# Causal attention with a fixed matmul order, halved value products and part of the row maxima taken as s0 + relu(s1 - s0)

**Profile.** One profiled execution on the slowest core, in us unless ns is written; L12 is line 12 of the kernel. 1 busy time (PEld: TensorE's weight loads), 2 busy tenths in 40 slices (PEclk: granted clock), 3 DMA queues, 4 the chain that ended last, 5 costly groups with the idle time before them and its releaser, 6 DMA issues. The chain is left out here.

```text
span 1508.4 us, 27417 instructions
## 1 busy us (share of the span) xinstructions
PE 1316.8 (87%) x9558; PEld 596.6 (40%) x9558; DVE 1272.9 (84%) x2268; ACT 998.8 (66%) x1316; POOL 324.4 (22%) x574
## 2 busy tenths in 40 slices
PE   4776999999999999999999986999767767689987
PEld 2454223232232332323322212766633334377754
DVE  6896999999999999999999933799868999665668
ACT  3452355888888888888888886666358665356642
POOL 3220000110102111020110202323100177300475
PEclk9897688999999999999999998999979889899999
DMA  6887312141423404242043024596372155686776
GB/s 206 269 257 219 57 33 45 20 81 29 83 46 41 85 7 79 46 79 49 11 76 74 12 48 116 169 315 198 136 232 86 56 171 184 215 253 205 229 227 194
DMA packets 158521, 186.16 MB, mean 123 GB/s; under 512 B 18228, under 2 KB 134708, under 8 KB 157364
## 3 DMA queue, kind: packets, MB, share of 16 engines
q1 hardware_dynamic: 135384, 151.45, 37.6%
q0 software_dynamic: 6144, 16.79, 3.6%
q10 hardware_dynamic: 16864, 16.26, 3.1%
HBM read 100.81 MB, written 83.36 MB: 122 GB/s over the span
## 5 line engine op out<-in xcount | busy, mean ns | idle before, releaser
L1334 DVE TENSOR_REDUCE att_m_part<-att_mx 128x1 f32<-128x512 f32 (+3 forms) x1152 | 680.8, 653 | 30.1 <-PE att_mx L1402 14.2
L1364 ACT ACTIVATE att_prob<-att_score,late_score_scale 128x1024 f32<-128x1024 f32 (+3 forms) x640 | 595.1, 986 | 167.2 <-PE att_score L1441 165.1
L1402 PE MATMUL att_mx<-early_kop,early_qop 48*128 48x512 f16 (+3 forms) x1280 | 354.6, 367 | 22.8 <-DVE att_m_part L1334 5.6
L1424 PE MATMUL att_pv<-att_prob,early_v 128*32 128x512 f32 (+3 forms) x2560 | 305.6, 550 | 2.0 <-POOL att_prob L1301 2.0
L1441 PE MATMUL att_score<-early_qop,early_kop 50*128 50x512 f16 (+3 forms) x1280 | 253.4, 358 | 10.3 <-ACT att_prob L1364 9.3
L1301 POOL TENSOR_SCALAR_AFFINE_SELECT att_prob<-att_prob 128x256 f32<-128x256 f32 x256 | 102.7, 406 | 671.4 <-ACT att_prob L1364 670.6
L1402 PEld LDWEIGHTS att_mx<-early_kop,early_qop 48*128 48x128 f16 x1280 | 98.5, 94 | 374.4 <-DVE att_m_part L1334 347.0
L2241 PE MATMUL rwkv_prod<-rwkv_xm,late_mixT 128*128 128x512 f32 x192 | 100.3, 675 | 37.1 <-ACT rwkv_kvr L2195 27.4
L1441 PEld LDWEIGHTS att_score<-early_qop,early_kop 50*128 50x128 f16 x1280 | 72.1, 94 | 72.5 <-ACT att_prob L1364 56.4
L1990 POOL DMA_INDIRECT rows<-rwkv_xs,routing_slot_i x64 | 69.6, 1087 | 112.2 <-DVE routing_slot_i L2082 93.0
L2462 POOL DMA_INDIRECT moe_yg<-results,routing_slot_i x64 | 64.6, 1009 | 128.6 <-issue 126.1
(11 more groups left out here) (264 smaller groups left out, 1752.9 us busy)
## 6 DMA issues: line engine op xcount, KB each, us to landing
va<-qkv_v SPq DMA_DIRECT2D x8, 1024.0 KB, 6.7
early_v<-va SPq DMA_DIRECT2D x8, 1024.0 KB, 7.5
moe_xt<-rows SPq DMA_DIRECT2D x30, 256.0 KB, 3.7
rows<-att_zeros SPq DMA_DIRECT2D x8, 928.0 KB, 6.5
early_kop<-qk SPq DMA_DIRECT2D x48, 128.0 KB, 4.4
routing_xp<-parts SPq DMA_DIRECT2D x24, 256.0 KB, 3.7
results<-moe_y ACTq DMA_DIRECT2D x24, 256.0 KB, 2.9
results<-blend_x ACTq DMA_DIRECT2D x22, 256.0 KB, 2.7
```

The lines of the kernel that those rows point to most:

```text
L1334: nc.vector.tensor_reduce(cells[:, sides[0]:sides[-1] + 1, some], mx[:, banks[0]:banks[-1] + 1, 0:len(hps) * w].rearrange("p a (h w) -> p ...
L1364: nc.scalar.activation(prob[:, r % (PROBS * HP), :, n0:], score[:, r % 2, :, n0:], ACT.Exp, scale=late_weights.score_scale[:, 0:1])\
L1402: op = nc.tensor.matmul(bank[:, n * w:(n + 1) * w], qop[rows, slot, t, hp, i * P:(i + 1) * P], kop[rows, slot, hp, c * GT:c * GT + w], sta ...
L1424: op = nc.tensor.matmul(pv[at, n0:], v[:, slot, j, at], prob[:, (st * HP + h // 2) % (PROBS * HP), h % 2, n0:], start=(j == 0), stop=(j == ...
```

**Starting point.**

- median of 3 runs: 1507.15 us (1505.18 to 1508.22)
- the profiled execution, its own time: 1510.13 us
- its span: 1508.4 us
- PE busy: 1316.8 us, 87% of the span
- DVE busy: 1272.9 us, 84%
- ACT busy: 998.8 us, 66%
- POOL busy: 324.4 us, 22%
- L1334, reductions to row maxima (DVE): 680.8 us in 1152
- L1364, exponentials (ACT): 595.1 us in 640
- L1424, value products (PE): 305.6 us in 2560
- attention, roughly: 165 to 930 us
- 190 to 880 us, windows summed: DVE busy: 660 us of 690
- 190 to 880 us, windows summed: ACT busy: 559 us of 690 (65 in the first 100 us, then 83 to 84 in each)

**Reference program.**

```python
def attn(x, w_qkv, w_out):                    # B, T, C = 2, 2048, 256; H = 16 heads of D = 16
    q, k, v = split(x @ w_qkv)                # to heads, q and k rotated
    att = einsum('bhtd,bhsd->bhts', q, k) / sqrt(D)
    att = where(causal_mask, -inf, att)
    att = softmax(att, axis=-1)
    o = einsum('bhts,bhsd->bhtd', att, v)
    return merge_heads(o) @ w_out

xn = layernorm(x)
x = x + attn(xn) + ffn(xn)                    # ffn with binarized weights
xn = layernorm(x)
x = x + rwkv(xn) + moe(xn)                    # recurrence; 8 experts, top 2, and a shared one
```

**Patch.**

- The order of PE (and with it of ACT) is no longer computed but written down as strings of letters: M a maxima entry, O a new difference (`over`), S a score, V a product. There is one string for the first passes, one repeated in the middle and one for the last.
- A product over all 512 queries with 0 < j <= 4t is cut into two pieces of 256 queries: 24 in each pass, 192 in all.
- In 56 places (query block 2 of pass 0 and block 3 of passes 0 to 5, 8 in each), each for two sides, 112 in all, the maxima of key chunks 0 and 1 are taken together. PE computes s1 - s0 into a score buffer, as q x k1 + q x (-k0); ACT takes its Relu into a new SBUF buffer `over` (7 deep); PE computes s0 into a maxima bank as before; DVE adds the two and takes the running maximum in one `tensor_tensor_reduce`. The chunk of s1 alone is no longer computed or reduced.
- POOL writes -k0 (`k_minus`) once for each pass. Score buffers are counted by a common `ring` of scores and differences. The store of query block 3 moves to the next pass on the DMA queue.

```diff
+FIRST_PASSES = (
+    "MMMMMMMMMMMMMMMMMMMMMMMMMMMMMMMMMSMMSMSMMOMSMMOSMMMMSOMMSMVVMMSOMMOMMOMMOMMOMMOMSMMMOOMOMOMMVSMMOMMS"
...
+EACH_PASS = (
+    "VSMMSMVSMSMMSVMSMMSMVMMSVMSMMSMVMSMMSVVMSMMVVMMSSMVVMMSVMSMVSMMVSMMSVMSMMVVMMSSMVVMSMMSVSMMSMSVMSSMM"
...
+LAST_PASSES = (
+    "MMSMMSMSVMSMSMMSMVMSMMSVSMMMSMVVMMSMVMMSSVMMVVMMSSMVVMSMVVMSMMVSMMSMVMSMVMSMVMSMSMVVSMMSMVMSMMSVVSSM"
...
     PROBS = 8
-    HELD = 3
     BANKS = 3
     LATE = QB - 1
+    PAIRED = [(0, LATE - 1)] + [(it, LATE) for it in range(NIT - 2)]
+    OVERS = 7
     def width(t, i, c):
         return GT if c < t else (i + 1) * P
-    def chunks(t):
+    def chunks(t, in_pairs=False):
         whole = [(i, tuple(range(HP)), t) for i in range(TG) if HP * width(t, i, t) <= GT]
-        rest = [(i, (hp,), c) for i in range(TG) for c in range(t + 1) for hp in range(HP)
-                if c < t or HP * width(t, i, t) > GT]
+        if in_pairs:
+            rest = [(i, (hp,), c) for i in range(TG) for hp in range(HP) for c in (0, *range(2, t + 1))
+                    if c < t or HP * width(t, i, t) > GT]
+        else:
+            rest = [(i, (hp,), c) for i in range(TG) for c in range(t + 1) for hp in range(HP)
+                    if c < t or HP * width(t, i, t) > GT]
         return [("max", t, *item, (a,)) for item in whole + rest for a in range(2)]
-    def with_turn(t, turned):
-        own = chunks(t)
-        return own[:6] + [("turn", turned)] + own[6:]
-
-    late = with_turn(LATE, LATE - 1)
-    early = [e for t in range(LATE) for e in with_turn(t, (t - 1) % QB)]
-    entries = [(0, e) for e in early if e != ("turn", LATE)]
-    for it in range(NIT):
-        entries += [(it, e) for e in late]
-        entries += [(it, e) if e == ("turn", LATE) else (it + 1, e) for e in early if it + 1 < NIT or e == ("turn", LATE)]
+    def paired(it, e):
+        return e[0] == "max" and e[4] == 0 and (it, e[1]) in PAIRED
+    def with_turn(it, t):
+        own = [(it, e) for e in chunks(t, (it, t) in PAIRED)]
+        return own[:6] + [(it, ("turn", t - 1)) if t else (it - 1, ("turn", LATE))] + own[6:]
+    order_of = [(it, t) for it in range(NIT) for t in range(QB)]
+    entries = [at for n, (it, t) in enumerate(order_of) for at in with_turn(it, t) if at[0] >= 0]
+    entries.append((NIT - 1, ("turn", LATE)))
     place = {entry: k for k, entry in enumerate(entries)}
+    pairs = []
+    for it, e in entries:
+        if paired(it, e) and (it, *e[1:4]) not in pairs:
+            pairs.append((it, *e[1:4]))
+    pair_of = {(it, e): pairs.index((it, *e[1:4])) for it, e in entries if paired(it, e)}
+    pair_end = [place[it, ("max", t, i, hps, 0, (1,))] for it, t, i, hps in pairs]
...
-        hand, back, mask, row, copy, soon = 250, 120, 420, 6500, 580, 200
...
+        halves = (slice(0, GT // 2), slice(GT // 2, GT))
+        work = {"M": [("max", k) for k in range(len(entries))], "O": [("over", n) for n in range(len(pairs))],
+                "S": [("score", it, st, hp) for it in range(NIT) for st in range(NS) for hp in range(HP)],
+                "V": [("value", it, st, cols) for it in range(NIT) for st, (t, j) in enumerate(steps)
+                      for cols in (halves if 0 < j <= TG * t else (slice(GT - columns(t, j), GT),))]}
+        letters = FIRST_PASSES + EACH_PASS * (NIT - 4) + LAST_PASSES
+        assert all(letters.count(kind) == len(work[kind]) for kind in work)
+        pieces = {kind: iter(work[kind]) for kind in work}
+        return [next(pieces[kind]) for kind in letters]
     order = matrix_order()
+    through = [at for at in order if at[0] in ("over", "score")]
+    ring = {at: r for r, at in enumerate(through)}
...
+        over = s.sb("over", [P, OVERS, 2, GT])
+        k_minus = s.sb("k_minus", [P, 2, HP, GT], F16)
...
+            def minus(it):
+                slot = it % 2
+                pool.wait_ge(first_in[slot], (it // 2 + 1) * FIRST)
+                if it > 1:
+                    last_pair = max(n for n, at in enumerate(pairs) if at[0] == it - 2)
+                    pool.wait_ge(score_done.sem, score_done.done(ring["over", last_pair]))
+                for a in range(2):
+                    rows = slice(HALF * a, HALF * a + ROWS)
+                    nc.gpsimd.tensor_scalar(k_minus[rows, slot], kop[rows, slot, :, 0:GT], -1.0, None, ALU.mult)\
+                        .then_inc(k_turned, 1)
+                    pool.wait_ge(k_turned, it * 2 + a + 1)
...
+                if paired(it, e):
+                    n, a = pair_of[it, e], sides[0]
+                    dve.wait_ge(exp_done.sem, exp_done.done(ring["over", n]))
+                    nc.vector.tensor_tensor_reduce(over[:, n % OVERS, a], mx[:, banks[0], 0:w], over[:, n % OVERS, a], 1.0,
+                                                   LOWEST, ALU.add, ALU.max, cells[:, a, some]).then_inc(m_found, 1)
+                    return
...
+                at = ring["score", it, st, hp]
+                act.wait_ge(score_done.sem, score_done.done(at))
+                nc.scalar.activation(prob[:, r % (PROBS * HP), :, n0:], score[:, at % 2, :, n0:], ACT.Exp,
                                      scale=late_weights.score_scale[:, 0:1])\
                     .then_inc(exp_done.sem, 1)
-            for kind, it, st, *hp in [at for at in order if at[0] != "max"]:
-                if kind == "score":
-                    exps(it, st, *hp)
-                elif st in last_step:
-                    copy_out(it, steps[st][0])
+            def overs(n):
+                at = ring["over", n]
+                if n >= OVERS:
+                    act.wait_ge(m_found, pair_end[n - OVERS] + 1)
+                act.wait_ge(score_done.sem, score_done.done(at))
+                nc.scalar.activation(over[:, n % OVERS], score[:, at % 2], ACT.Relu).then_inc(exp_done.sem, 1)
+
+            for kind, *at in order:
+                if kind == "over":
+                    overs(*at)
+                elif kind == "score":
+                    exps(*at)
+                elif kind == "value" and at[1] in last_step:
+                    copy_out(at[0], steps[at[1]][0])
...
+            def differences(n):
+                it, t, i, (hp,) = pairs[n]
+                slot, at = it % 2, ring["over", n]
+                if n == 0 or pairs[n - 1][0] < it:
+                    pe.wait_ge(first_in[slot], (it // 2 + 1) * FIRST)
+                    pe.wait_ge(k_turned, it * 2 + 2)
+                    if it == 0:
+                        pe.wait_ge(att_in.third_in, att_in.THIRD)
+                pe.wait_ge(exp_done.sem, exp_done.freed(at, 2))
+                for step, moving in enumerate((kop[:, slot, hp, GT:2 * GT], k_minus[:, slot, hp])):
+                    for a in range(2):
+                        rows = slice(HALF * a, HALF * a + ROWS)
+                        op = nc.tensor.matmul(score[:, at % 2, a], qop[rows, slot, t, hp, i * P:(i + 1) * P], moving[rows],
+                                              start=step == 0, stop=step == 1)
+                op.then_inc(score_done.sem, 1)
+            def products(it, st, cols):
                 slot = it % 2
                 t, j = steps[st]
-                n0 = max(0, j - TG * t) * P
                 if j == 0:
                     pe.wait_ge(o_copied.sem, o_copied.freed(it * QB + t, 1))
-                if st in diagonal:
-                    pe.wait_ge(masked.sem, masked.done(it * (len(diagonal) * HP) + (diagonal.index(st) * HP + HP - 1)))
-                else:
-                    pe.wait_ge(exp_done.sem, exp_done.done(it * NP + (st * HP + HP - 1)))
+                if cols.start == GT - columns(t, j):
+                    if st in diagonal:
+                        pe.wait_ge(masked.sem, masked.done(it * (len(diagonal) * HP) + (diagonal.index(st) * HP + HP - 1)))
+                    else:
+                        pe.wait_ge(exp_done.sem, exp_done.done(ring["score", it, st, HP - 1]))
                 for h in range(HG):
                     at = slice(2 * D * h, 2 * D * (h + 1))
-                    op = nc.tensor.matmul(pv[at, n0:], v[:, slot, j, at], prob[:, (st * HP + h // 2) % (PROBS * HP), h % 2, n0:],
+                    op = nc.tensor.matmul(pv[at, cols], v[:, slot, j, at], prob[:, (st * HP + h // 2) % (PROBS * HP), h % 2, cols],
                                           start=(j == 0), stop=(j == TG * (t + 1) - 1))
-                op.then_inc(pv_done.sem, 1)
+                if cols.stop == GT:
+                    op.then_inc(pv_done.sem, 1)
```

More of the change, by code:

```diff
@@ L1042, in batch_rows @@
     return d[:, b * T:(b + 1) * T].rearrange("h (q t) -> h q t", q=P // HEADS)
+FIRST_PASSES = (
+    "MMMMMMMMMMMMMMMMMMMMMMMMMMMMMMMMMSMMSMSMMOMSMMOSMMMMSOMMSMVVMMSOMMOMMOMMOMMOMMOMSMMMOOMOMOMMVSMMOMMS"
+    "VMOMSMMVMSMMSVMMOMVSMMSVMMSVMSMVSMVMSMMSVVSMMSVSMSMMSVMMVSSMMVSMMMSVMMVSMSMVMSMVMSMVMSMVSMMSVMMSMSMM"
+    "VMSMMSMVMSMMSVVMMSSMMVVMMSSMVVSMMSVSMMVSMMVVMSSMMVMSMVMSMMOMVMMSVMOMMVMOMSMVMMSMOMMVMSMSMVMSMVMMSVMO"
```

(49 more changed lines are left out.)

**Estimate beforehand.** VectorE was taken to bound the attention phase from 190 to 880 us, with ScalarE the likely bound afterwards. A stretch 46 us shorter, less about 8 given back, made 38 us less: 1469 us, range 1448 to 1492.

**Outcome.** Change in run time: -3.2%.

The changed kernel takes 1458.32 us (median of 4; 1456.74 to 1463.95) against 1507.68 us for the kernel before. The ratio is 0.9676, with a 95% interval of 0.9642 to 0.9711: 49 us less.

What follows compares the result with a forecast made beforehand.

Steps and rivals of the forecast that it cites:

- The limit named: Attention phase, 190 to 880 us: VectorE is the bound, busy 96.16 of 100 us in the window 490 to 590 us.
- slack behind its 97% busy: TensorE, 490 to 590 us: looks full at 97.06, but its modelled ends cover waits for reductions to free banks.
- VectorE's relief: 56 chunk pairs: four reductions of 0.62 us become two additions of 0.69 us, so VectorE loses 62 us.
- ScalarE's 59 us: 56 chunk pairs: ScalarE gains 56 Relu passes over 1024 columns at 1.06 us each, 59 us in all.
- TensorE's exchange of maxima for differences: Each pair on TensorE: two maxima matmuls go and four difference matmuls come, about even.
- The 19 us for cut products: TensorE: cutting 192 product groups in half costs 0.10 us each, 19 us.
- The new limit: Attention phase after the change: ScalarE becomes the likely bound, its work rising from 559 to 618 us.
- 46 for the stretch: 190 to 880 us: with ScalarE kept 96% full the stretch takes 644 us, 46 less.
- 8 given back: 190 to 880 us: TensorE's extra matmuls and imperfect interleaving of three nearly full engines give back about 8 us.
- ScalarE's 618 us of work at 96% full: 190 to 880 us: ScalarE's 618 us of work, kept as full as VectorE was, takes 618/0.96 = 644 us.
- The way to the other side: Attention phase: little TensorE slack, halved products, differences and a fixed order blocking on score buffers give about 1520 us; slower 0.09.
- finer interleaving: TensorE's order: products cut in half let scores and maxima in sooner; no size given.

**Why the prediction was right.**

**The outcome and its main cause.** The kernel went from 1507.7 to 1458.3 us, 49 us less, in the attention phase (last exponential at 869.3 instead of 915.6 us). VectorE's work on the row maxima was the limit, at 96 of 100 us. The pairs took 54 us of it away (680.8 to 626.5 us) and gave ScalarE 56 Relus, 55.8 us, which it had room for, since it stood at 84 of 100 us. From the first reduction to the last, VectorE was busy 697.7 of 730.5 us before and 631.0 of 685.9 after. Without the pairs the stretch could not have been shorter than those 697.7 us in any order, so the pairs are needed for the 45 us gained there. This relief becomes time only where TensorE's fixed order keeps all three engines fed. With the same search for an order, the kernel took 1549.0 us without pairs and 1477.2 us with them; the changed kernel's own string makes that 1458.3. With pairs and whole products in an order built by the timing model of before it took 1708.1 us. How the 49 us divide between pairs and order is not shown.

**The limit named was the right one.** The forecast said that VectorE bounds the stretch and that TensorE has slack behind its 97% busy. TensorE's weight loads for the maxima waited 347 us for a reduction before and 99 after. In a stretch 45 us shorter TensorE did 20 us more of products (305.6 to 325.6 us) and the differences besides (52 us, with 59 us of maxima matmuls gone). So the slack was there. Cutting the products of the kernel before in two, back to back, changed nothing (1509.4 us, ratio 1.0006), but that is no proof of it, for there the products' time did not grow (306.7 us).

**The prices.** VectorE's relief was forecast at 62 us and measured 54: the new addition takes the 0.69 us it was priced at, but an accumulator read of 83 ns follows each. The Trainium skill, page VectorE: DVE Perf Modes, section on two Vector instructions with no wait between them, says that an operation that writes out its accumulator is two instructions; the trace agrees, with 112 reads. ScalarE's 59 us were 55.8. TensorE's exchange of maxima for differences was forecast as about even and was. The 19 us for cut products were near the 20 measured, but by luck. The forecast divided by groups of four records; a product of four heads shows as eight, so its own rows give 2 x 20.4/32 - 242.3/223 = 0.19 us for each of 192 cuts, 36 us.

**The new limit was named wrongly.** The forecast had ScalarE as the next bound, at 96% full. It reached 93% (594 of 640 us from 190 to 830 us), and is not the bound: with the Relus over half of their columns (1024 to 597 ns each) the kernel took 1461.2 us, no less. Half of the addition's work on VectorE gave nothing either (1460.7), and 30 us less of products on TensorE gave 5 (1453.3). All three together gave 13.5 us (1444.8). In the passes with pairs the single reliefs saved at most 1.5 us and all three 11.2. The three engines limit one another. By the code they do so through two score buffers, three banks of maxima and one list; which of these holds most was not tested.

**The size.** The forecast was 38 us, made of 46 for the stretch and 8 given back to extra matmuls and imperfect interleaving. The last reduction came 45 us earlier and the tail kept its length; so the 46 came and the 8 did not. That the 46 fit is luck in part. It is ScalarE's 618 us of work at 96% full, and at the 93% reached that work would have taken 665 us, a gain of 25. But only 594 us of it lay in the stretch: ScalarE had done 20.4 us instead of 11.1 between 165 and 190 us already, and some was left for after the last reduction. The start is one place that paid. From 190 to 290 us ScalarE's wait for scores fell from 31.6 to 5.6 us, its work rose from 65 to 93 us, and TensorE's granted clock was 1.00 instead of 0.88, which no sum over steady windows shows. How much of the 49 us that start is worth by itself was not separated.

**The way to the other side was underrated.** The forecast gave a fixed order that blocks 1520 us. Orders built by the old timing model are far worse with a lighter VectorE: 1708 us with pairs and whole products, and 1614 us for the kernel before with 112 of its reductions left out, 70 us less work. In the latter the maxima run ahead of the next pass's keys and values, for which that model has no time, and TensorE stands still for 6.3 to 23.6 us, five times. So with this change and such an order the outcome would have been a loss of 100 us or more, not 12; the quality of the order was the largest term, and the forecast had no price for it.

**Halves.** The forecast had them pay in finer interleaving. In the changed kernel's string, whole products cost 34 us (1492.1). With an order of their own they took 1477.6 us, and halves with an order found in the same way 1477.2. But the string with halves lost 11 us to one stall before its first exponential, and from there on was 13 us shorter (711.0 against 724.5 us). So about 15 of the 34 us were a misfit between string and pieces, and what halves are worth by themselves is open.

What stays open: whether a good order without pairs would beat 1507 us. The search found none (1549.0), but the replay behind it had forecast 25 us less than before where 40 more were measured, and its string met 27 us of waits behind stores. By VectorE's work the most such an order could give from the first reduction to the last is 33 us. The store of query block 3 that moved was not tested by itself; neither trace, before or after, shows a wait for a store.

**What to carry to other kernels.**

When the engine that sets the pace is at 96% and its neighbour at 84%, moving work between them pays about what the sum of durations says, as long as the order of issue is made anew for the new durations. A fixed order is part of the work's timing. Take work away from the limiting engine while the model that makes the order leaves out a wait, and the kernel can become slower (70 us less work, 106 us more time, with 88 us of waits for loads that the model did not know). Before comparing two orders found by a search, look in both traces for a single stall at the start: one of 11 us hid a difference of 13. To find the limit of a balanced kernel, relieve each engine singly and then all at once; three results of nothing, nothing and 5 us beside 13.5 for all say that there is no single one.

**What the hardware showed that was not expected.**

- Two products of 256 columns back to back held TensorE for 1.00 us, as long as one of 512. The same piece between others took 0.57 us. What a cut costs depends on what stands next to it.
- TensorE's granted clock fell with stalls that the order made: 1.00 in the changed kernel from 490 to 590 us, 0.86 where the pairs were taken out of its string, 0.50 for 10 us after a stall of 6.8 us for a row of maxima in the kernel with fewer reductions. A bad order is thus paid twice. The Trainium skill, page TensorE: Matmul & The Clock Gate, section on what is actually happening, has the gate at half or full rate with nothing between; the window at 0.50 agrees with the lower level, and means such as 0.86 are stretches at either.
- Saturated, ScalarE's 1024-column exponentials started closer together than their mean duration of 1.12 us: five took 5.22 us in the changed kernel at 423.65 us, which is (5.22 - 1.11) / 4 = 1.03 us apart.
